# Graph kernel on one core: GpSimd's split of the next x waits for the attention weights, the head products go from fp32r pairs to single fp32 products, and four pieces of work change places

**Profiler page.** One profiled execution on the slowest core, in us unless ns is written; L12 is line 12 of the kernel. 1 busy time (PEld: TensorE's weight loads), 2 busy tenths in 40 slices (PEclk: granted clock), 3 DMA queues, 4 the chain that ended last, 5 costly groups with the idle time before them and its releaser, 6 DMA issues.

```text
span 409.5 us, 5446 instructions
## 1 busy us (share of the span) xinstructions
PE 384.6 (94%) x1970; PEld 329.2 (80%) x1970; DVE 256.7 (63%) x731; ACT 146.5 (36%) x317; POOL 116.2 (28%) x138
## 2 busy tenths in 40 slices
PE   4999999999999999899999998999999999998990
PEld 3778899898888998888889978887899798875670
DVE  6878756354584435964665449645665386578866
ACT  3321412321125234222153562130617622345453
POOL 2601040120024500322658203126564001273114
PEclk9999999999999999999999999999999999999996
DMA  8200000300002300601443106114431220141015
GB/s 220 43 2 0 2 0 0 106 0 2 0 0 104 103 2 2 205 0 51 78 128 105 51 27 177 55 53 77 117 116 51 59 96 2 51 77 27 2 51 154
DMA packets 26943, 24.54 MB, mean 60 GB/s; under 512 B 2978, under 2 KB 20260, under 8 KB 26916
## 3 DMA queue, kind: packets, MB, share of 16 engines
q1 hardware_dynamic: 23348, 17.90, 14.2%
q0 software_dynamic: 2752, 6.29, 7.3%
q10 hardware_dynamic: 816, 0.00, 0.1%
HBM read 15.28 MB, written 8.91 MB: 59 GB/s over the span
## 4 chain that ended last, share of the span: by engine, by line
PE 74%; DVE 17%; ACT 4%; DMA 1%; POOL 1%; issue 1%; SPq 1%; DVEq 0%
PE yps L717 20%; PE left L785 20%; PE left L807 16%; PE att L717 7%; PE yps L750 5%; DVE tv L1259 3%; PE att L773 2%; DVE smg L1350 1%; DMA r<-in_adj_dram 1%; DVE tv L1253 1%; DVE gl L1242 1%; DVE y L1234 1%; PE att L814 1%; DVE sme L1352 1%; ACT r L546 1%
## 5 line engine op out<-in xcount | busy, mean ns | idle before, releaser
L717 PE MATMUL yps<-rh,kth 128*128 128x384 f32 x192 | 65.3, 340 | 2.5 <-DVE y L1227 2.5
L717 PE MATMUL yps<-rh,ktl 128*128 128x384 f32 x192 | 64.3, 335 | 0.0
L717 PE MATMUL yps<-rl,kth 128*128 128x384 f32 x192 | 64.3, 335 | 0.0
L1217 DVE TENSOR_TENSOR ktl<-left,kth 128x512 fp32r<-128x512 f32 x32 | 22.0, 688 | 38.1 <-ACT kth L538 38.1
L1225 DVE TENSOR_TENSOR y2l<-yps,y2h 128x256 fp32r<-128x256 f32 x32 | 13.5, 422 | 49.0 <-ACT y L562 48.8
L561 ACT ACTIVATE y2h<-yps 128x256 fp32r<-128x256 f32 x32 | 12.3, 386 | 78.3 <-PE yps L717 78.3
L717 PEld LDWEIGHTS yps<-rh,kth 128*128 128x128 f32 x192 | 36.1, 188 | 3.6 <-DVE y L1227 3.1
L717 PEld LDWEIGHTS yps<-rl,kth 128*128 128x128 f32 x192 | 36.1, 188 | 0.3
L397 POOL CAST xh<-xraw 128x512 fp32r<-128x512 f32 x15 | 10.0, 669 | 92.4 <-DMA xraw<-in_x_dram 75.2
L717 PEld LDWEIGHTS yps<-rh,ktl 128*128 128x128 f32 x192 | 36.0, 188 | 0.0
L538 ACT ACTIVATE kth<-left 128x512 fp32r<-128x512 f32 x32 | 19.0, 594 | 36.3 <-PE left L785 36.3
(11 more groups left out here) (302 smaller groups left out, 917.5 us busy)
## 6 DMA issues: line engine op xcount, KB each, us to landing
xraw<-in_x_dram SPq DMA_DIRECT2D x16, 256.0 KB, 4.1
x_rows<-y SPq DMA_DIRECT2D x12, 256.0 KB, 2.2
r<-x_rows SPq DMA_DIRECT2D x3, 1024.0 KB, 5.5
out_dram<-r SPq DMA_DIRECT2D x12, 256.0 KB, 2.3
u_rows_d<-tv SPq DMA_DIRECT2D x6, 256.0 KB, 2.1
r<-in_adj_dram SPq DMA_DIRECT2D x4, 256.0 KB, 3.8
out_dram<-xraw SPq DMA_DIRECT2D x4, 256.0 KB, 2.6
r<-u_rows_d,small POOLq DMA_INDIRECT x12, 5.3
```

The lines of the kernel that those rows point to most:

```text
L717: mm = pe.matmul(out_ap, l, r, start=(i == 0), stop=(i == len(todo) - 1))
L1217: dve.tensor_tensor(ktl[:, b % 2, j, :], left[(j - 1) % 2][:, :], kth[:, b % 2, j, :].bitcast(F32), ALU.subtract).then_inc(left_free, 1)
```

**Old kernel.**

| | us |
|---|---|
| median of 3 runs (lowest to highest) | 410.22 (409.78 to 412.11) |
| the profiled execution's own time | 411.28 |
| its span | 409.5 |
| PE busy | 384.6 (94%) |
| DVE busy | 256.7 (63%) |
| ACT busy | 146.5 (36%) |
| POOL busy | 116.2 (28%) |

**Computes.**

```
x = layernorm(x + L0(x))         # x (16, 512, 128): 16 batches, 512 nodes, 128 features
x = layernorm(x + L1(x))

# L0: 8 Euler steps of a linear system on the nodes
h = x @ fc_in_w.T + fc_in_b
h = h + dt * (alph * 0.5 * (adj @ h - h) + h @ w_eff - h + x0)      # 8 times, dt = 1/8

# L1: attention over 256 edges (src, dst), 4 heads of 32 features
Xq, Xv = H @ W_lin.T, H @ W_val.T
e = sum(leaky_relu(Xq[src] + Xq[dst], 0.2) * a) + log(adj[src, dst] + 1e-8)
attn = exp(e - segment_max(e)[src]) / segment_sum(exp(e - segment_max(e)[src]))[src]
Y = segment_sum(attn * Xv[dst], src);  return Y @ W_out.T
```

**Patch.** Six edits. (1) In chunks with attention, GpSimd waits for the attention weights (`attn_ready`) before it splits the first two batches of the next x. (2) The weights are kept as one fp32 tile instead of an fp32r high and low part: DVE makes one product in place of two products and a subtraction, and TensorE makes four fp32 products with an fp32 `headrow` in place of eight fp32r ones. (3) On ACT the normalisation of tile 2 of the second norm comes behind two copies of gathered rows, and that of tile 3 behind the copies of the linear products. (4) On DVE the second `sum_edges` comes behind `s_add(c, 0)`. (5) In the tail the scatter for the edge tiles is interleaved, so that bank 0 gets its second edge tile before bank 3 gets its first. (6) In the tail the last gather of GpSimd waits for the last x1 tile's norm on DVE.

```diff
@@ sizes and tiles
-    SM = 8
+    SM = 7
-        headrow = sb("headrow", [P, CB, D], F32R)
-        attn_h, attn_l = sb("attn_h", [P, E], F32R), sb("attn_l", [P, E], F32R)
+        headrow = sb("headrow", [P, CB, D])
+        attn = sb("attn", [P, E])
@@ gpsimd body
                     pool.wait_ge(x_loaded, 16 * NT * (c + 2))
+                    if attend:
+                        pool.wait_ge(attn_ready, c)
                     split_x(c + 1, 0)
                     split_x(c + 1, 1)
@@ gpsimd tail
                 root(0, cc, 3, 1)
+                pool.wait_ge(ln_dve[0], cc + 1)
                 gather_z(cc - 1, range(PAIRS + 1, NT))
@@ scalar body
                 y_copy(c, 1, 1)
-                if c >= 2:
-                    normalise(1, c - 2, 2, r2)
                 if attend:
                     gather_hi(c - 1, 2, att[0][:, :], gh[:, 0, :])
                     gather_hi(c - 1, 3, att[1][:, :], gh[:, 1, :])
                     if c >= 2:
-                        normalise(1, c - 2, 3, r2)
+                        normalise(1, c - 2, 2, r2)
...
                 if attend:
                     lin(c - 1, 1, *att)
+                    if c >= 2:
+                        normalise(1, c - 2, 3, r2)
                 baby_hi(c, 3, 2)
@@ tensor attention
-                        mm = accumulate(banks[p][:, (b % 2) * E:(b % 2 + 1) * E], [(headrow[:, b, :], x) for x in (attn_h[:, :], attn_l[:, :])])
+                        mm = pe.matmul(banks[p][:, (b % 2) * E:(b % 2 + 1) * E], headrow[:, b, :], attn[:, :], start=True, stop=True)
                     mm.then_inc(head_ready, 1)
@@ tensor tail
-                for t in range(ET):
+                def scatter(t, n):
                     pe.wait_ge(u2_lo, t + 1)
-                    for n in range(NT):
-                        cols = slice(n * P, (n + 1) * P)
-                        pe.matmul(last_bank(n)[:, :], onesrc[:, t, cols], uh[:, t, :], start=False, stop=False)
-                        mm = pe.matmul(last_bank(n)[:, :], onesrc[:, t, cols], ul[:, t, :], start=False, stop=(t == ET - 1))
-                        if t == ET - 1:
-                            mm.then_inc(z_ready, 1)
+                    cols = slice(n * P, (n + 1) * P)
+                    pe.matmul(last_bank(n)[:, :], onesrc[:, t, cols], uh[:, t, :], start=False, stop=False)
+                    mm = pe.matmul(last_bank(n)[:, :], onesrc[:, t, cols], ul[:, t, :], start=False, stop=(t == ET - 1))
+                    if t == ET - 1:
+                        mm.then_inc(z_ready, 1)
+
+                for n in range(NT - 1):
+                    scatter(0, n)
+                scatter(1, 0)
+                scatter(0, NT - 1)
+                for n in range(1, NT):
+                    scatter(1, n)
@@ vector softmax_weights
                 sm(cc, 7, dve.reciprocal(smg[:, :], sme[:, :]))
-                dve.tensor_tensor(attn_h[:, :], smf[:, :], smg[:, :], ALU.mult)
-                sm(cc, 8, dve.tensor_tensor(sme[:, :], smf[:, :], smg[:, :], ALU.mult))
-                dve.tensor_tensor(attn_l[:, :], sme[:, :], attn_h[:, :].bitcast(F32), ALU.subtract).then_inc(attn_ready, 1)
+                dve.tensor_tensor(attn[:, :], smf[:, :], smg[:, :], ALU.mult).then_inc(attn_ready, 1)
@@ vector body
-                    for p in range(2):
-                        attend_values(c - 1, p, att[p][:, :], v_weighted)
-                        sum_edges(c - 1, p)
+                    attend_values(c - 1, 0, att[0][:, :], v_weighted)
+                    sum_edges(c - 1, 0)
+                    attend_values(c - 1, 1, att[1][:, :], v_weighted)
                 s_add(c, 0)
+                if attend:
+                    sum_edges(c - 1, 1)
                 s_split(c, 0)
```

**Predicted.** The prediction took TensorE to bound the chunks; removed waits, added fp32 products and the tail gave -5.0 + 2.35 - 0.25 = -2.9 us, so 407.3 us, range 405.9 to 409.3.

**Effect.** The edit saved 1.0% of the run time.

| | before | changed |
|---|---|---|
| median of 4 runs each (lowest to highest), us | 411.05 (409.78 to 412.11) | 406.05 (405.83 to 406.75) |
| ratio, with its 95% interval | | 0.990 (0.988 to 0.993) |
| profiled execution: own time, span, us | 411.28, 409.5 | 406.08, 404.3 |
| DVE busy, us | 256.7 | 248.2 |
| PE busy, us | 384.6 | 386.0 |

A forecast was written before the change was run, and what follows sets the result against it.

The forecast's parts named there:

- TensorE bounds the chunks, so removed waits and added products count in full: Chunks, 120 to 365 us: TensorE waits only 5.0 us in all, otherwise works through its list, so both count in full.
- The removed waits are worth 5.0 us: TensorE's waits in the chunks: 2.5 us on y, 1.6 on s and 0.9 on gl all go, together 5.0 us.
- the forecast gain in the chunks (2.65): Chunks: 5.0 us of removed waits less 2.35 us of added fp32 head products in three chunks.
- The wait on y goes, as the second product and the subtraction go: Softmax weights on DVE: dropping 1.51 and 0.72 us of work removes two waits of 1.2 us, 2.5 us in all.
- The wait on s goes, as the addition passes two scans: First addition to S on DVE: it now passes two scans, ending three waits of 0.5 us, 1.6 us in all.
- The feared way to the other side: Chunks: fp32 products cost 0.78 us four times and waits stay, as DVE and GpSimd meet elsewhere; 413.3 us; slower given 0.05.
- The fp32 products cost 0.78 us more per chunk: Head products on TensorE: four fp32 take 1.72 us, eight fp32r start within 0.94; 0.78 us more per chunk, 2.35 in three.
- The forecast's 0.94 us for the eight: Head products on TensorE before the change: the eight fp32r products were taken to start within 0.94 us.
- The tail gains 0.25 us: Tail: slower head products cost about 0.2 us, bank 0 finishes one scatter pair (0.46 us) earlier; net 0.25 us less.

**Why the direction was right and the forecast gain too small.**

**The main cause.** The change is faster because it takes seven waits out of TensorE's list, which otherwise never stops in the chunks. Two are on y: TensorE's bank is free only after DVE has split its last result, and that split stands behind the attention weights. Three are on s: a bank that the first addition to S frees, behind scans on DVE. Two are on gl: the low part of the gathered rows, late behind a normalisation on ACT. By starts of products, the two waits on y cost 14.12 - 12.57 = 1.55 and 14.09 - 12.57 = 1.52 us; the three waits on s 0.83, 0.86 and 0.83 us (the three giant groups take 9.02, 9.05 and 9.02 us with the wait, 8.19 without); the two waits on gl 0.74 us each. That is 3.07 + 2.52 + 1.48 = 7.07 us. The fp32 head products give 2.28 us of it back, as the kernel with the fp32r pairs restored shows. 7.07 - 2.28 = 4.79 us, against 4.92 us measured from the first product of chunk 1 to the first tile of the tail, a stretch called the middle below; 0.13 us stays unassigned, and the tail brings 0.25 us more.

**"TensorE bounds the chunks, so removed waits and added products count in full": right.** Put the two ACT norm tiles back and the middle grows by 1.48 us, twice the 0.74 us between the starts; put the fp32r pairs back and it shrinks by 2.28 us. Neither change was absorbed elsewhere.

**"The removed waits are worth 5.0 us": the step that failed, by its size.** The forecast took the idle time that the profile lists for TensorE as the price of a wait. It is less than the price. A record of a 512-column product lasts 0.39 us, but the next one starts 0.23 us after it, so idle time begins to count only 0.16 us after the next product could have started; and the first product after a pause holds its successor back 0.34 us in place of 0.23. A wait recorded as 0.54 us so costs 0.54 + 0.16 + 0.11 = 0.81, against 0.83 to 0.86 read from the starts. Seven waits at about 0.3 us each beyond the record are the 2.1 us between the forecast gain in the chunks (2.65) and its proper sum (4.79). With ACT's norm tiles alone put back the middle lost 1.48 us, where the idle time says 0.9: so the missing gain was in the waits themselves. The same overlap is why TensorE's busy time in the middle stayed at 242.4 us, though its products grew. The Trainium skill's page "TensorE: Matmul & The Clock Gate", section "Single matmul latency", gives (398 + N) / 2.4 ns for a single bf16 product at full clock, which is 379 ns for 512 columns; the trace is near it with 390 ns, for fp32r. Its section "Back-to-back issue gap" gives N / 2.4 + 2.5 ns between isolated products, 216 ns for 512 columns, and the trace is near that with 230. For a sustained stream of weight loads and products the same section gives about 131 ns, and there the trace differs: its stream keeps to 230 ns.

The forecast of 407.3 us lies only 1.25 us above the measured 406.05, although its gain is 2.1 us short. The rest is luck: it started from 410.22 us, the median of three runs of the kernel before, and the median of four runs is 411.05. The measured sum, 4.79 + 0.25 us, taken from 410.22 would have given 405.2 us.

**"The wait on y goes, as the second product and the subtraction go": right that it goes, but this was one of two sufficient reasons.** With GpSimd's wait taken out and the single product kept, no wait came back (the middle took 242.87 us against 242.90). With the fp32r pair restored and GpSimd's wait kept, none came back either. With both undone the two waits on y returned at 0.8 to 0.9 us, and the middle grew by 2.49 us over that with the pairs alone. What made the weights late was the meeting of the two: beside GpSimd's split of x the second product took 0.83 to 1.51 us and the subtraction 0.71 to 1.40; apart from it, 0.42 us each. The kernel before shows this by itself: in chunk 3, with no next x to split, its long chain took 0.42 us for each operation and TensorE had no wait on y. The Trainium skill's page "SBUF — State Buffer", section "Who interferes with whom", says that a DVE instruction with two SBUF inputs contends with a GpSimd instruction that reads SBUF, and one with at most one SBUF input doesn't. The trace agrees: the products and the subtraction read two SBUF tiles and were slowed, while the y splits, with one input in PSUM, took 0.41 us beside the same work of GpSimd.

**"The wait on s goes, as the addition passes two scans": true of the pairs, not of the kernel as changed.** With the scans back in their old place and the fp32 products kept, no wait is recorded and only 0.26 us is lost. The giant products simply start later behind the longer head products, and reach their bank within 0.1 us of its coming free. With the fp32r pairs the same edit is worth 2.81 us. So the two edits cover one wait, and the fp32 products pay for what the other has for nothing. A third way stands open: before the change the second pair of scans ran beside GpSimd's split of the weighted values and took 2.32 us, where the first took 1.27. These 1.05 us are more than the 0.83 to 0.86 that each wait cost, so keeping the two apart may be enough; no run tried it alone.

**The feared way to the other side, that DVE and GpSimd would only meet elsewhere (413.3 us): it did not come.** Beside the later split of x the y splits take 0.42 us as before, and the scans behind the addition to S take 1.46 us.

**"The fp32 products cost 0.78 us more per chunk": right.** 1.73 us for four against 0.96 for eight fp32r ones, and 2.28 us in three chunks by putting the pairs back, against 2.35 forecast. The forecast's 0.94 us for the eight was itself a near coincidence: it is the distance from the first start to the last in the tail, where the first product stood behind a wait; in the chunks that distance is 0.84 us, and 0.96 counts to the start of the next group. This is the part of the change that loses: with the pairs back and everything else kept, the kernel took 404.74 us (0.983 of the kernel before, 0.978 to 0.988), and by the middle and tail of its trace it is 2.5 us better than the changed one.

**"The tail gains 0.25 us": right, with one half tested and one read from the traces.** From the end of the middle on the kernel took 40.06 us before and 39.81 after. With the pairs back it took 39.55 to 39.60, so the fp32 products cost 0.2 to 0.25 us there, and the other tail edits bring 0.5. That these are the interleaved scatter's, 0.46 us by its two products, is read from the traces and was not tried alone: counted from the end of the middle, the scatter starts at 26.06 us before and at 26.08 with the pairs back, the last norm's first statistics at 28.68 and 28.21. This leaves the later gather nothing to within 0.02 us, though it wasn't tried alone either.

**What to carry to other kernels.**

Price a wait of a bounding TensorE from the start of the last product before it to the start of the second one after it, less two normal spacings, and not by its idle time; many short waits are worth far more than they are listed at. Before shortening a chain of one engine at the price of work on the bounding one, look whether another engine's neighbour makes it long: here a wait in GpSimd's list, at no cost, did what 2.3 us of products did. And undo edits singly and in pairs: of two edits that cover one wait, either can look worthless when it alone is undone, as GpSimd's wait and the old place of the scans did here (0.0 and 0.26 us).

**What the runs showed of the hardware that was not expected.**

The opening varies by about 2 us between executions; the four of the kernel with the fp32r pairs have spans from 401.5 to 403.9 us. In the profiled one of them the first baby products start 0.43 us apart up to 15.42 us; in the kernel before they start 0.23 us apart from the second on. First that run, then the kernel before (timelines of PE):

```profile
13.71 0.63 PE L788 MATMUL left<-p1h,xh 128*128 128x512 f32 x1
14.14 0.63 PE L788 MATMUL left<-p1l,xh 128*128 128x512 f32 x1
```

```profile
11.74 0.39 PE L785 MATMUL left<-p1h,xl 128*128 128x512 f32 x1
11.97 0.39 PE L785 MATMUL left<-p1h,xh 128*128 128x512 f32 x1
```

The granted clock is listed as 1.00 for both stretches, so it doesn't tell the two apart here; the spacing does. The Trainium skill's page "TensorE: Matmul & The Clock Gate", section "Wait — 56ns, not 53.3ns?", gives a start-to-start time of 426.7 ns for 512 columns at 1.2 GHz and 215.7 at 2.4 GHz. The trace agrees with the first (430) and is near the second (230). So the slow stretch has the spacing of the lower of the two levels, though the listing has 1.00. Chunk 1 began at 123.62 us in that execution, at 123.07 in the one with ACT's norm tiles put back, and between 121.2 and 121.6 in the six others, which is why whole spans were not compared.
